# Filler matmuls in PE's waits of a six-stage decoder kernel, and the value projection of the path attention moved ahead of the sums of squares

## What was changed

A helper issues matmuls of ones in bf16 into a PSUM region that is free at that time; their results are not read. It is called ahead of waits of PE in the stages s3 to s6, with counts from 3 to 12. In the path attention a second helper adds products of zeros to an accumulating PSUM region (start and stop are both false) ahead of the dots and of the picks. The projection of the values stands ahead of the two sums of squares instead of behind them. Three waits for the first keys and values of the next stage stand in block step 3 instead of ahead of the first output transpose.

```diff
--- before.py
+++ after.py
@@ -56,6 +56,16 @@
     act.add_instruction(mybir.InstLoadActFuncSet(
         name=nc.get_next_instruction_name(), engine=mybir.EngineType.Activation,
         act_func_set_id=LN_EXP_SET, ins=[], outs=[]))
+
+
+def keep_warm(pe, g, bank, count):
+
+    values = g["ones"][:].bitcast(BF16)
+    for _ in range(count):
+        if bank.shape[-1] == W:
+            pe.matmul(bank.rearrange("p (a w) -> p a w", a=2), values[:, 0:P], values[:, None, :].to_broadcast([P, 2, 2 * P]), start=True, stop=True)
+        else:
+            pe.matmul(bank, values[:, 0:P], values[:, 0:bank.shape[-1]], start=True, stop=True)
 
 
 def chunk_of(g, n):
@@ -829,6 +839,8 @@
                 mm.then_inc(s_ready, 1)
 
             def transposes(pr, n):
+                if chunk_count == 1:
+                    keep_warm(pe, g, z1[:], 5)
                 pe.wait_ge(exp_ready, n * PAIRS + pr + 1)
                 if inside(n, -1) or pr:
                     pe.wait_ge(pt_copied, (n * PAIRS + pr) * 2)
@@ -839,6 +851,8 @@
                     mm.then_inc(pt_ready, 1)
 
             def weigh(pr, n, u):
+                if chunk_count == 1:
+                    keep_warm(pe, g, z1[:], 3)
                 pe.wait_ge(pt_copied, (n * PAIRS + pr) * 2 + 2)
                 if inside(n, -1) or pr:
                     pe.wait_ge(o_scaled, n * PAIRS + pr)
@@ -921,8 +935,11 @@
             if router:
                 pe.wait_ge(norm.x_ready, norm.count(LAST - 1))
                 router.score(pe, g, LAST - 1)
+            keep_warm(pe, g, o_ps[:], 4)
             project_half(1)
+            keep_warm(pe, g, o_ps[:], 4)
             norm.last_tensor(pe, LAST)
+            keep_warm(pe, g, o_ps[:], 10)
 
         @block.scalar
         def _(act):
@@ -1391,6 +1408,7 @@
         def _(pe):
             router.score(pe, g, CHUNKS - 1)
             ex.gate_half(pe, 0, 0)
+            keep_warm(pe, g, bits_ps[:, W // 2:], 10)
             pe.wait_ge(positive_counted, 1)
             pe.matmul(misc_ps[:, 1:2], same[:], count[:, 0:1], start=True, stop=True).then_inc(p_step, 1)
 
@@ -1421,6 +1439,7 @@
             pe.wait_ge(above_counted, 1)
             pe.matmul(misc_ps[:, 2:3], same[:], count[:, 0:1], start=True, stop=True).then_inc(p_step, 1)
             ex.down_whole(pe, NE - 2, 1)
+            keep_warm(pe, g, bits_ps[:, W // 2:], 6)
             pe.wait_ge(ranked, 1)
             pe.matmul(bits_ps[:, 0:1], before[:], rank[:, T - 1:T], start=True, stop=True).then_inc(p_step, 1)
             ex.down_whole(pe, NE - 1, 0)
@@ -1428,6 +1447,7 @@
             pe.wait_ge(part_ready, 1)
             pe.matmul(misc_ps[:, 4:5], same[:], part[:], start=True, stop=True).then_inc(p_step, 1)
 
+            keep_warm(pe, g, bits_ps[:, W // 2:], 8)
             pe.wait_ge(weight_ready, 1)
             pe.wait_ge(ex.silu_ready, 2 * NE)
             pe.wait_ge(ex.up_used, 2 * NE)
@@ -1449,7 +1469,9 @@
                     mm = pe.matmul(out, g["centre"][:], ex.y[:, e, half * HW:(half + 1) * HW], start=(e == 0), stop=(e == NE - 2))
                     if e == NE - 2:
                         mm.then_inc(centred_sum, 1)
+            keep_warm(pe, g, shares_ps[0], 4)
             norm.last_tensor(pe, 0)
+            keep_warm(pe, g, shares_ps[0], 10)
 
         @block.scalar
         def _(act):
@@ -1659,7 +1681,9 @@
                     mm.then_inc(share_ready, 1)
 
             inputs.wait(pe)
+            keep_warm(pe, g, shares_ps[:, 1], 4)
             pe.matmul(shares_ps[0:NR, 0], w_router[:], X[:, 0:W], start=True, stop=True).then_inc(logits_ready, 1)
+            keep_warm(pe, g, shares_ps[:, 1], 8)
             for k in range(NE):
                 ex.gate(pe, k)
                 if k == 0:
@@ -1676,6 +1700,7 @@
                 spread_share(k)
 
             pe.wait_ge(ex.silu_ready, 2 * NE)
+            keep_warm(pe, g, ex.gate_ps[:, 0, HW:], 12)
             pe.wait_ge(summed, NE - 2)
             for half, out in enumerate(y_halves):
                 pe.matmul(out, g["centre"][:], total[:, half * HW:(half + 1) * HW], start=True, stop=False)
@@ -1892,6 +1917,7 @@
             return stage_semaphore(nc, g, tag + name)
 
         low = sb("low", [KT * LOW, BC, S])
+        zeros = sb("zeros", [P, 2 * P], BF16)
 
         PT = sb("PT", [P, BC, H, S])
         room = PT[:].rearrange("p b h s -> p (b h s)")
@@ -1976,6 +2002,7 @@
             pool.memset(low[0:2 * LOW, :, 0:2], 0.0).then_inc(consts, 1)
             pool.wait_ge(pw.loaded, 16 * len(pw.rest))
             pool.tensor_scalar(TQ[:, :, BLK:], pw.eye[:, None, :].to_broadcast([P, 2 * MQ, DH]), 1.0, None, ALU.mult).then_inc(consts, 1)
+            pool.memset(zeros[:], 0.0).then_inc(consts, 1)
             pool.memset(Vbd[:], 0.0).then_inc(zeroed, 1)
             pool.wait_ge(zeroed, 1)
             for r in range(2):
@@ -2017,6 +2044,7 @@
             pe.matmul(banks[0:KT * LOW, 0], pw.low[:], own_x, start=True, stop=True).then_inc(low_ready, 1)
             pe.matmul(banks[:, 1], pw.qkv[:, 0], own_x, start=True, stop=True).then_inc(q_ready, 1)
             pe.matmul(banks[:, 2], pw.qkv[:, 1], own_x, start=True, stop=True).then_inc(k_ready, 1)
+            keep_warm(pe, g, banks[:, 7], 4)
             pe.wait_ge(pw.folded, 2)
             pe.wait_ge(low_copied, KT)
 
@@ -2025,18 +2053,23 @@
                           start=True, stop=True).then_inc(raw_ready, 1)
             pe.matmul(banks[:, 3], pw.bt[:, 0], own_x, start=True, stop=True).then_inc(z_ready, 1)
             pe.matmul(banks[:, 0], pw.bt[:, 1], own_x, start=True, stop=True).then_inc(z_ready, 1)
-            for r in range(2):
-                pe.wait_ge(squared, r + 1)
-                pe.matmul(banks[:, 4 + r], pw.same[:], raw[:, r, 0], start=True, stop=True).then_inc(sumsq_ready, 1)
-
             pe.wait_ge(silu_ready, 4)
             for b in range(BC):
                 for r in range(2):
                     mm = pe.matmul(banks[r * S:(r + 1) * S, 6 + b // 4, b % 4 * D:(b % 4 + 1) * D], X[:, b * S:(b + 1) * S],
                                    pw.qkv[:, 2], start=True, stop=True)
             mm.then_inc(v_ready, 1)
+            for r in range(2):
+                pe.wait_ge(squared, r + 1)
+                pe.matmul(banks[:, 4 + r], pw.same[:], raw[:, r, 0], start=True, stop=True).then_inc(sumsq_ready, 1)
+            pe.wait_ge(consts, 3)
+
+            def add_zeros(count):
+                for _ in range(count):
+                    pe.matmul(inside_ps[:, 0, 0:2 * P], zeros[:, 0:P], zeros[:], start=False, stop=False)
 
             def dots_k(t):
+                add_zeros(4)
 
                 pe.wait_ge(kw_ready, t)
                 for r in range(2):
@@ -2045,6 +2078,8 @@
 
             def dots_q(t, r):
                 size = MQ * (2 * BLK - t)
+                if t < BLK - 2:
+                    add_zeros(4)
                 pe.wait_ge(qw_ready[r], BLK - t)
                 for a in range(0, size, W):
                     part = slice(a, min(a + W, size))
@@ -2053,6 +2088,8 @@
 
             def logits_inside(i):
                 seen = i + 1 if i else BLK
+                if i:
+                    add_zeros(4)
                 pe.wait_ge(qk_ready, i + 1)
                 for r in range(2):
                     mm = pe.matmul(inside_ps[:, r].rearrange("p (m j) -> p m j", j=BLK)[:, :, 0:seen], pw.pick[:, i],
@@ -2092,10 +2129,6 @@
 
             def turn_out(pair):
                 pe.wait_ge(o_scaled, pair + 1)
-                if pair == 0:
-                    pe.wait_ge(coming.k_copied, 1)
-                    pe.wait_ge(coming.v_copied[0], 4)
-                    pe.wait_ge(coming.out_copied, 2)
                 for r in range(2):
                     half, at = divmod(pair, PAIRS // 2)
                     mm = pe.transpose(ot_halves[half][r][:, at * P:(at + 1) * P], O[:, pair % 2, r], ident[:])
@@ -2127,8 +2160,16 @@
                 if n == 1:
                     pe.wait_ge(inside_ready, 1)
                     coming.project(pe, g["centre"], (banks[:, 6],), banks[:, 7, 0:W // 2], banks[:, 7, W // 2:])
+                if n == 3:
+                    pe.wait_ge(coming.k_copied, 1)
+                    pe.wait_ge(coming.v_copied[0], 4)
+                    pe.wait_ge(coming.out_copied, 2)
+                if n >= 3:
+                    keep_warm(pe, g, banks[:, 6], 4)
                 turn(n - 1)
+            keep_warm(pe, g, banks[:, 6], 8)
             turn(NB - 1)
+            keep_warm(pe, g, banks[:, 6], 5)
 
 
             pe.wait_ge(state_copied, NB - 2)
@@ -2144,8 +2185,11 @@
                     turn_out(pair - 1)
             project_half(0)
             turn_out(PAIRS - 1)
+            keep_warm(pe, g, banks[:, 3], 4)
             project_half(1)
+            keep_warm(pe, g, banks[:, 3], 4)
             norm.last_tensor(pe, 0)
+            keep_warm(pe, g, banks[:, 3], 10)
 
         @block.scalar
         def _(act):
```

## The computation

```python
# path attention, per head (16 heads of 8, R = 2), t = 64
q, k, v = x @ q_w.T, x @ k_w.T, x @ v_w.T
w_raw = silu(causal_conv3(x @ w1.T @ w2.T))
Wdir = Ah * cos(theta) + Bh * sin(theta)
Wdir = Wdir * rsqrt(sum(Wdir * Wdir, -1) + 1e-6)       # the sums of squares
beta = sigmoid(x @ bt_w.T + bt_b) * 2
Bmat = solve_triangular(strict(w w^T) * beta + I, strict(w k^T) * beta)
logits = (q k^T - incl(q w^T) @ Bmat) * SCALE           # then the causal softmax
o = softmax(logits) @ v
x = layernorm(x + o @ o_w.T)

# masked cross attention: keys and values from the context
scores = where(mask == 0, -1e9, q k^T / sqrt(8))
x = layernorm(x + softmax(scores) @ v @ Wo.T + bo)

# top-2 experts
scores = softmax(x @ gate_w + gate_b); weights, indices = top_k(scores, 2)
x = layernorm(x + mean(shared experts) + sum(weights * chosen experts))
```

## Where the time went without the edit

| | |
|---|---|
| time, median of 3 runs | 686.89 us (686.21 to 686.89) |
| profiled execution, slowest core (core 5) | 689.4 us |
| the other seven cores in the profile | 679.7 to 682.1 us |
| mean granted TensorE clock, core 5 | 0.888 |
| mean granted TensorE clock, other cores | 0.900 to 0.910 |
| PE busy | 568.6 us (82%) |
| DVE busy | 398.4 us (58%) |
| ACT busy | 333.1 us (48%) |
| POOL busy | 217.9 us (32%) |

### Its profile

How to read it: one execution, slowest core, us unless ns; L and a number is a source line. 1 busy time by engine, 2 the same in 40 slices (tenths; PEclk the granted TensorE clock), 3 DMA queues, 4 the chain that set the end, 5 groups by cost and what they waited for, 6 DMA issues and landing times. The chain is left out here.

```text
span 689.4 us, 12403 instructions; the slowest of 8 cores (679.7 to 689.4 us)
## 1 busy us (share of the span) xinstructions
PE 568.6 (82%) x5104; PEld 403.0 (58%) x5104; DVE 398.4 (58%) x722; ACT 333.1 (48%) x563; POOL 217.9 (32%) x179
## 2 busy tenths in 40 slices
PE   6899999678889898899787777777676596787996
PEld 3677777356667666677554353344255483464884
DVE  2655554695766767673688745588655412424354
ACT  3467776725666666755343427100033413455664
POOL 1437768350000000000133223586721002351643
PEclk9999999978999999999699998698966956757999
DMA  8900000011211122100000005000000000200000
GB/s 225 288 0 2 0 1 0 1 29 25 48 31 35 35 40 47 29 5 1 1 0 1 1 3 181 0 0 1 2 3 5 4 2 5 76 1 1 0 1 15
DMA packets 22951, 19.78 MB, mean 29 GB/s; under 512 B 18224, under 2 KB 20016, under 8 KB 22000
## 3 DMA queue, kind: packets, MB, share of 16 engines
q1 hardware_dynamic: 22896, 19.00, 10.8%
HBM read 15.06 MB, written 0.26 MB: 22 GB/s over the span
## 5 line engine op out<-in xcount | busy, mean ns | idle before, releaser
L825 PE MATMUL s_s_ps<-s_Kbd,s_Qbd 128*128 128x512 f32 x216 | 65.8, 444 | 17.2 <-DVE s_E L1012 7.9
L946 ACT ACTIVATE s_E<-s_E 128x1024 f32<-128x1024 f32 x36 | 38.1, 1059 | 81.3 <-DVE s_E L1012 81.3
L1246 POOL TENSOR_TENSOR s_h<-s_u,s_a 128x512 f32<-128x512 f32 x16 | 20.1, 1276 | 161.8 <-ACT s_u L1215 161.8
L1010 DVE TENSOR_REDUCE s_top<-s_s_ps 128x16 f32<-128x1024 f32 x36 | 44.0, 1223 | 36.9 <-PE s_s_ps L825 23.1
L825 PEld LDWEIGHTS s_s_ps<-s_Kbd,s_Qbd 128*128 128x128 f32 x216 | 41.8, 208 | 30.7 <-issue 21.3
L848 PEld LDWEIGHTS s_o_ps<-s_Vbd,s_PT 128*64 128x64 f32 x1152 | 39.4, 146 | 18.4 <-ACT s_PT L973 15.7
L848 PE MATMUL s_o_ps<-s_Vbd,s_PT 128*64 128x18 f32 x1152 | 42.9, 218 | 4.4 <-ACT s_PT L973 4.2
L1012 DVE TENSOR_TENSOR s_E<-s_s_ps,s_top 128x1024 f32<-128x1024 f32 x36 | 44.1, 1224 | 1.2
L2051 PE MATMUL s_banks<-s_PT,s_same 128*128 128x512 f32 (+8 forms) x60 | 30.4, 649 | 17.0 <-DVE s_PT L2284 17.0
L837 PE MATMUL s_t_ps<-ident,s_E 128*128 128x128 f32 x288 | 42.8, 296 | 0.0
L973 ACT COPY s_PT<-s_t_ps 128x512 f32<-128x512 f32 x72 | 38.5, 585 | 6.5 <-PE s_t_ps L837 6.3
(11 more groups left out here) (454 smaller groups left out, 1427.8 us busy)
## 6 DMA issues: line engine op xcount, KB each, us to landing
s_Kbd<-s_K SPq DMA_DIRECT2D x112, 32.0 KB
s_C<-in_ctxT SPq DMA_DIRECT2D x9, 256.0 KB, 3.2
others<-in_xT SPq DMA_DIRECT2D x1, 1792.0 KB, 13.5
s_raw_experts<-in_s_gate SPq DMA_DIRECT2D x1, 1280.0 KB, 9.5
s_raw_experts<-in_s_up SPq DMA_DIRECT2D x1, 1280.0 KB, 12.1
s_raw_experts<-in_s_down SPq DMA_DIRECT2D x1, 1280.0 KB, 5.9
s_w_down<-in_s_down SPq DMA_DIRECT2D x1, 1024.0 KB, 10.0
s_raw_experts<-in_s_gate SPq DMA_DIRECT2D x1, 1024.0 KB, 12.0
```

The costliest lines, as they stand in the source:

```text
L825: mm = pe.matmul(s_ps[:, b], Qbd[u][:, q, at], Kbd[:, u, k, at], start=(q == 0), stop=(q == k == 1 and not masked))
L946: act.activation(E[:, pr % 2], E[:, pr % 2], ACT.Exp, scale=DH ** -0.5).then_inc(exp_ready, 1)
L1010: dve.tensor_reduce(top[:, e], s, AX_X, ALU.max).then_inc(top_ready, 1)
```

## Timing with the edit

Run time stayed within half a per cent, down by 0.38%.

The kernel with the change took 686.63 us, the median of 21 runs (683.02 to 704.01), beside 688.44 us for the kernel before in the same sessions. The ratio is 0.9962 (95% interval 0.9944 to 0.9980): faster by 0.4%, or 2.6 us. The ratio is taken over the executions in which no die ran longer than the other at a lower clock (the 704.01 us is not among them); the two medians differ by 1.8 us. The forecast was 8 us.

The account below looks back on a forecast made before the run. Where the change acts, no single engine bounds: PE, DVE and ACT hand over small steps, PE slowed by its low clock. Gains of 14.5 us less 7 of costs, about 8 net from 689.4, were forecast as 679 us, range 668 to 689.

Parts of the forecast that it names:

- The weighing will save 3.5 us, as the clock falls back on the way: Path attention's weighing, PE alone: 8.5 instead of 14.2 us at the upper rate; 3.5 us saved expected, not 5.7.
- The second attention will save 7 us: Second attention, 583 to 623 us: transposes and weighing at the upper rate save 7 us; unneeded fillers cost 2 us.
- The dots will gain 2.5 and cost 2 us: Path attention's dots near 440 us: 2.5 us gained if the clock holds, 2 us of cost.
- The third stage's end will gain 1.5 us: End of the third stage: 1.5 us gained if the clock holds.
- Four fillers in each block step cost 2 us: Five block steps: four fillers in each stand also where PE did not wait, costing 2 us.
- About 1 us around the last router matmul: Around the last router matmul: fillers cost about 1 us.
- the sum: Whole kernel: gains of 14.5 us less costs of 7, net about 8 us or 1.2% of 689.4 us.
- Projecting the values earlier only fills a wait: Value projection: moving it earlier only fills a wait; no gain or cost entered for it.
- The rival of 694 us: Short waits let the clock fall, fillers run twice as long: 14 us cost against about 7 gain; slower given 0.15.

## Looking back

### Why the prediction was right in its direction and wrong in its size

**The main cause of the outcome.** The kernel became faster by 0.4% because 13 filler matmuls, 8 ahead of the last transposes of the path attention and 5 behind them, let the 256 small weighing matmuls of the path attention run at TensorE's upper level. With these 13 alone the kernel took 683.91 us, 0.9904 of the time before (0.9866 to 0.9942); with all the others and without these 13 it took 691.68 us, 1.0040 of it (1.0008 to 1.0072). The three moved waits alone do not do it: in the kernel that had them and the zeros, but no filler of ones, the weighing stayed at 15.3 us. The other additions gave back more than half of that gain: 1.3 us in the top-2 experts and about 1 us at the end of the first cross attention, where the fillers stood ahead of work that PE could already have done, and nearly 2 us that came with the products of zeros.

**"The weighing will save 3.5 us, as the clock falls back on the way".** The direction was right and the size too small. The forecast put the weighing at 14.2 us before (twice 7.02 is 14.0), without the transposes between its matmuls; with them it took 15.3. It fell from 15.3 to 9.9 us, and the part of the stage behind the last exponential from 25.7 to 19.5, 6.2 us. The clock did fall back, on four of eight cores (10.4 to 11.4 us there, 8.6 on the others), but late. Whether it falls differs from core to core, and why was not found. The doubt came from a true reading, that a stretch of these matmuls at 0.50 with PE busy all the time stays at 0.50; with the 13 fillers taken out it still did so for 16 us. Entered at 1.00, most of them were done before the clock fell. The Trainium skill, in "TensorE: Matmul & The Clock Gate", section "What's actually happening", says that the throttled state is the default and that activity releases it. The windows agree in that both levels are there. They also show a stretch in which work did not raise the clock: 16 us of these matmuls, with PE busy throughout, stayed at 0.50.

**"The second attention will save 7 us", against 2 us of cost.** This is the step that failed. The masked cross attention took 43.1 us before and 44.2 after: 1.1 us lost where 5 were to be saved. This miss of 6 us is as large as what lies between the forecast of 8 us and the measured 2.6. The 7 us were read off core 5, the slowest in the profile before, which had spent 46.4 us there at a mean granted clock of 0.63, while the other seven cores had 42.1 to 43.2 us at 0.74 to 0.81. With the change the clock there was 0.85 to 0.92 on every core, and no core took less than 43.8 us. Where the clock falls in that stage differs from core to core. With the fillers of both cross attentions and of the top-2 experts taken out, all else as in the change, the stage took 42.5 to 48.9 us, mean 44.7; with them 43.9 to 44.7, mean 44.2. The fillers narrow the spread at nearly no gain in the mean. Core 0 before and core 5 after show why the fast cores gain nothing: before, the transposes of the later pairs already took 1.09 us, and 1.04 after, with about 1.9 us of fillers more per pair.

```profile
603.54 1.04 PE L849 MATMUL s_t_ps<-ident,s_E 128*128 128x128 f32 x8
...
604.52 0.81 PE L66 MATMUL s_z<-ones 128*128 128x512 bf16 x3
605.30 1.11 PE L862 MATMUL s_o_ps<-s_Vbd,s_PT 128*64 128x18 f32 x32
```

**"The dots will gain 2.5 and cost 2 us".** The net in the dots came out, 73.4 us before and 73.3 after, but for another reason. With the zeros and no filler of ones the clock in 444 to 492 us went from 0.89 to 1.00 on core 1, and DVE was busy 41 of the 48 us in both, so the round trip is mostly DVE's. The dots took 74.0 us then. With the value projection moved and nothing else they took 74.4, so the zeros gave at most a few tenths back. In 436 to 444 us, where the gain was looked for, the clock on core 2 was still 0.52 with the full change. The cost of about 2 us was there, but behind the dots: see the block steps.

**"The third stage's end will gain 1.5 us".** That stage gained nothing: 80.7 and 80.8 us, and its first product came 0.5 us late behind the fillers of the stage before. The 14 fillers at its end paid in the path attention instead, as told below.

**"Four fillers in each block step cost 2 us".** The part grew by 1.9 us, but not by these fillers: taking only them out gave back 0.7, and among the kernels with the zeros the part took 47.5 to 48.1 us with them and 47.2 to 47.4 without. PE pauses for "issue" in these steps anyway, 11.5 us per core before; with only these fillers out, such pauses rose from 11.2 to 14.2 us. The growth comes with the 104 products of zeros ahead of these steps: dots and block steps together took 120.9 to 121.4 us in the five kernels that had them and 118.8 to 119.6 in the three that had not. How products ahead of the block steps lengthen them is open.

**"About 1 us around the last router matmul".** Right: 62.9 to 64.2 us, and back at 63.0 with the fillers of that stage and of the end of the one before taken out.

**Left out of the sum.** At the end of the first cross attention the last projection needs nothing that is late, and four fillers stand ahead of it, then four more ahead of the variance. Core 0 after:

```profile
326.58 1.03 PE L66 MATMUL s_o_ps<-ones 128*128 128x512 bf16 x4
327.45 0.59 PE L877 MATMUL s_ot_ps<-s_OT,s_wo 128*128 128x256 f32 x2
327.88 1.03 PE L66 MATMUL s_o_ps<-ones 128*128 128x512 bf16 x4
328.74 0.59 PE L114 MATMUL s_s_ps<-s_rstd,ones 128*128 128x256 f32 x2
```

From the router matmuls ahead of them to the stage's end core 0 took 5.8 us after and 4.9 before, and the first two stages ended 1.4 us earlier with these fillers out (the spread over cores there is 4 to 6 us, so only the 0.9 us is firm). Ten more stand behind each stage's last variance. At the end of both cross attentions and of the path attention they outlast ACT's and DVE's work, and the next stage's first product came 0.5 us later than before (1.4 us instead of 0.9 behind DVE's last product, at the first cross attention). At the end of the third stage they do not: the next product came 1.0 us behind DVE's last one in both kernels.

**"Projecting the values earlier only fills a wait".** Right in the total: that move alone gave 1.0025 of the time before (0.9998 to 1.0051), and the begin of the stage stayed at 17.9 us on seven of eight cores. But it emptied another wait: PE then stood idle for 4.04 us ahead of the dots, and these took 74.4 us instead of 73.4, with the block steps as much shorter. The 1.2 us gained at the begin in the mean, which the sum did not have, come from the clock. On core 1 the first two products of the stage took 1.07 us with the change and 1.99 before, and the four raw projections behind them ended 0.8 us sooner after the stage's begin. The 14 fillers at the end of the third stage stand ahead of those two products, and the change's four fillers at this place stand behind them, so the gain is put down to the 14; no run left out either group alone.

**The sum.** In the mean of the eight cores the parts add up to 1.0 us less (679.6 to 678.6 at the last product). The time is that of the slowest core, and that gained more, 2.6 us by the ratio. It fits that the parts with fillers spread less over the cores (43.9 to 44.7 against 42.1 to 46.4 in the masked cross attention); how much of the 2.6 us is due to this was not measured. That the time fell at all owes something to luck: the weighing gave 2.7 us more than forecast, and without that surplus hardly any gain would have been left. The rival of 694 us, in which the fillers run at the lower rate, did not come about: the mean clock was 0.94 to 0.95, and the eight fillers ahead of the last transposes took 1.89 us on the slowest core.

**The quick weighing costs the next stage.** In the two kernels that had the quick weighing but no fillers in the masked cross attention, that stage took 44.9 and 44.7 us; in the three without either, 43.1, 42.8 and 43.4. Core by core, the twelve cores of those two kernels that weighed at the upper level to the end took 45.4 us there in the mean (42.5 to 48.9), and the four on which the clock had fallen in the weighing 43.0 (42.4 to 43.3). With fillers in that stage no core of the change took more than 44.7. So some of the gain in the weighing is lost again behind it. Why the clock then falls at a worse place was not tested.

### What to carry to other kernels

A filler is worth its place only ahead of a real wait, and only where PE-bound work behind it would otherwise start at the lower level; here 13 of them, ahead of 256 small matmuls, did nearly all the good. Whether a wait is real is read in the rows of the kernel before: no idle time in brackets means that each filler adds its whole length. What a higher clock would give must be read on several cores, not on the slowest alone, and only where DVE or ACT does not set the pace. Work moved out of one wait into another leaves the first one empty, so look at what the clock does there.

### What the runs showed of the hardware

- Back-to-back matmuls of 18 columns with PE busy 16.00 of 16 us left the granted clock at 0.50; entered at 1.00, the same 256 matmuls held it to the end (8.6 us) on six of eight cores in each of the three runs that had the 13 fillers and lacked some or all of the others, and on four of eight with the full change.
- The weighing costs 3.91 us for 128 matmuls at the upper level and 7.02 us at the lower one, so even matmuls this small go with the clock.
- Waits of 1.06 and of 1.86 us between fillers did not cost the upper level; after a wait of 2.75 us, with no fillers in it, the next transposes took 1.97 us instead of 1.09, the lower level. A short wait is no surety: in the masked cross attention without fillers, one core lost the upper level behind a wait of 1.86 us (transposes of 1.09, then 1.97 us) and another kept it over 1.66 us.
- Within the 32 by 32 matmuls of the block steps PE pauses for "issue", by 0.7 to 2.4 us at a time on core 1 before and by 11.5 us per core in all. In the kernels with the zeros it was 11.2 to 12.9 us with fillers in these steps and 12.4 to 14.2 without.
- 104 products of zeros between the steps of the dots raised the granted clock of 444 to 492 us from 0.89 to 1.00 on core 1, and PE's busy time from 33.25 to 41.12 us; the dots became no quicker by more than a few tenths of a us.
